# A linear-attention stage whose key-value sums and output are made node by node, with 130 columns of value, ones and low parts moving

## The chip, the cores and the metric

The kernel runs on one core of one Trainium2 chip. The metric is device time in microseconds (us); less is better. The core has a matrix engine (TensorE, PE; its weight loads are listed as PEld), VectorE (DVE), ScalarE (ACT), GpSimd (POOL) and SyncE (SP), which only issues DMAs here. PE multiplies a block of weights that it has loaded (at most 128 x 128) with a moving block of up to 512 columns, and writes to PSUM, a memory in eight banks of 2 KB per partition.

## The reference

The model has 1250 nodes of 1024 numbers. Two graph layers, an attention mixer and a feed-forward net follow one another; the change is in the mixer, up to its output projection:

```python
qkv = x @ w_qkv
q, k, v = jnp.split(qkv, 3, axis=-1)              # 16 heads of 64
# feature map: 64 -> 256 features
z = jnp.einsum('bhtd,hdf->bhtf', x, proj)
return jnp.exp(z - jnp.max(z, axis=-1, keepdims=True))
...
kv = jnp.einsum('bhtf,bhtd->bhfd', k_prime, v)    # 256 x 64 for each head
k_sum = jnp.sum(k_prime, axis=2)
z = 1.0 / (jnp.einsum('bhtf,bhf->bht', q_prime, k_sum) + 1e-06)
out = jnp.einsum('bhtf,bhfd,bht->bhtd', q_prime, kv, z)
```

## The kernel before

`stage_attention` (L975 to L1479) works on the 16 heads as 8 pairs (HP), 128 columns of the weights each. The nodes are 10 tiles of 125 (NT, M), worked on two at a time in 5 steps (STEPS); two tiles are 250 nodes (PAIR).

Numbers keep their precision as two parts: a high part is the number cast to fp32r, the low part the difference. A product of two such numbers takes three matmuls (high x high, high x low, low x high), and whatever is multiplied is first split by two engines, mostly ACT for the high and DVE for the low part.

A pair has two halves of 5 steps. In the **k half** PE projects two tiles of keys onto the features (L1394, L1395); DVE takes the maxima (L1278), ACT the exponentials (`features`, L1182) and their high part (L1189), DVE the low part (`split_k`, L1283); PE adds the keys times the values to `ps_kv` (`add_kv`, L1404: the values with a column of ones are the weights, 66 columns, and 256 features move). Between these, PE makes the q of this pair (`gemm`, L1380 to L1382: 1250 nodes in three pieces of 418 or 414). In the **q half** the same is done with queries; each tile of features is turned to features by nodes (`turn_q`, L1421, eight transposes for two tiles), split (`keep_turned`, ACT L1213, DVE L1305), and multiplied by kv (`multiply`, through `exact_product`, L131 to L133). Here PE makes the k of the next pair in between. `ps_kv` is turned once a pair (`turn_kv`, L1413). In the kv of a head the 64 columns of the other head are filled with k_sum, so a product gives numerators in one half of the partitions and each denominator 64 times in the other.

The quotient: ACT adds 1e-6 to the denominators (L1218, L1219), DVE inverts 128 x 250 of them (`divide`, L1310) and multiplies twice (L1313, L1314); POOL splits the result (`split_att`, L1121, L1123), and SP stores its parts (`store`, L1063, L1064). There is one buffer each for `att_hi` and `att_lo`; the POOL copy into it waits until all earlier stores have landed (`att_out`).

The order on each engine is written out by hand, pair by pair; pairs 1 to 6 run in a loop on PE, ACT and DVE, 1 to 5 on SP and POOL. The quotients of steps 3 and 4 are finished in the next pair's k half. SP issues the loads of the next pair (weights L1054, projection L1058, values L1067) behind the stores of those two. In the last pair the first layer's activations are loaded for a later stage (hT, L1088).

Of the kernel before, what the change touches and what calls it, by code (L numbers as in the profile page):

```python
# [974 lines left out]
def stage_attention(nc, space, w_qkv, proj, xT_hi, xT_lo, ident, v_dram, oT_hi_dram, oT_lo_dram,  # L975
                    hT_hi_dram, hT_lo_dram, next_raw, w_next):


    with ExitStack() as stack:
        m = Pool(nc, stack, "att")  # L980
        raw = {n: space.sb(f"raw_{n}", [P, KC, P], F32) for n in "qk"}
        w_hi = {n: space.sb(f"w{n}_hi", [P, KC, P], F32R) for n in "qk"}
        w_lo = {n: space.sb(f"w{n}_lo", [P, KC, P], F32R) for n in "qk"}
        headT = {n: [space.sb(f"{n}T_{h}", [P, N], F32R) for h in range(2)] for n in "qk"}
        raw_v = space.sb("raw_v", [P, NT, 2, HD], F32)
        v_hi = space.sb("v_hi", [P, NT, 2, VW], F32R)
# [8 lines left out]
        qf_hi = space.sb("qf_hi", [P, 2, 4, PAIR], F32R)  # L995
        qf_lo = space.sb("qf_lo", [P, 2, 4, PAIR], F32R)
        kvT = space.sb("kvT", [VW, 2 * NF], F32)
        kv_hi = space.sb("kv_hi", [P, 4, P], F32R)
        kv_lo = space.sb("kv_lo", [P, 4, P], F32R)
        den = space.sb("den", [P, PAIR], F32)  # L1000
        att = space.sb("att", [P, PAIR], F32)
        att_hi = space.sb("att_hi", [P, PAIR], F32R)
        att_lo = space.sb("att_lo", [P, PAIR], F32R)
        ps_g = [m.psum(f"ps_g{i}", [P, BANK]) for i in range(2)]
        ps_z = [m.psum(f"ps_z{i}", [P, BANK]) for i in range(2)]
        ps_t = [m.psum(f"ps_t{i}", [P, BANK]) for i in range(2)]
        ps_kv = m.psum("ps_kv", [P, BANK])
        ps_o = m.psum("ps_o", [P, BANK])
        raw_in = {n: m.sem(f"raw_{n}_in") for n in "qkvp"}
        h_in = m.sem("h_in")  # L1010
        w_hi_ready = {n: m.sem(f"w{n}_hi_ready") for n in "qk"}
        w_ready = {n: m.sem(f"w{n}_ready") for n in "qk"}
        pj_hi_ready = m.sem("pj_hi_ready")
        pj_ready = m.sem("pj_ready")
        g_done = {n: m.sem(f"{n}_done") for n in "qk"}
        t_hi_ready = {n: m.sem(f"{n}T_hi_ready") for n in "qk"}
        t_ready = {n: m.sem(f"{n}T_ready") for n in "qk"}
# [6 lines left out]
        kvT_ready = m.sem("kvT_ready")  # L1024
        kv_turned = m.sem("kv_turned")
# [5 lines left out]
        v_hi_ready = m.sem("v_hi_ready")  # L1031
        v_ready = m.sem("v_ready")
        out_done = m.sem("out_done")
        den_ready = m.sem("den_ready")
        inv_ready = m.sem("inv_ready")
        att_ready = m.sem("att_ready")
# [3 lines left out]
        blank = m.sem("blank")  # L1040
        held = m.sem("held")
        next_in = m.sem("next_in")
        block = stack.enter_context(nc.Block())
        half = lambda t: slice((t % 2) * M, (t % 2) * M + M)
# [3 lines left out]
        BANKS = {"q": ((0, "k", 0, 2), (1, "k", 0, 3), (0, "q", 0, 1)),  # L1048
                 "k": ((1, "q", -1, 2), (0, "q", -1, 3), (1, "k", 0, 1))}

        @block.sync
        def _(sp):
            def load_w(n, hp):
                sp.dma_start(raw[n][:, :, :], panel(w_qkv[:, OFF[n] * D:(OFF[n] + 1) * D], hp)).then_inc(raw_in[n], 16)  # L1054

            def load_p(hp):
                for r in HALVES:
                    sp.dma_start(raw_p[r, :].rearrange("d (h f) -> d h f", h=2),  # L1058
                                 proj[ds(hp * 2, 2), :, :].rearrange("h d f -> d h f")).then_inc(raw_in["p"], 16)

            def store(hp, s):
                sp.wait_ge(att_split, hp * STEPS + (s + 2))
                sp.dma_start(oT_hi_dram[ds(hp * P, P), s * PAIR:(s + 1) * PAIR], att_hi[:, :].bitcast(F32)).then_inc(att_out, 16)  # L1063
                sp.dma_start(oT_lo_dram[ds(hp * P, P), s * PAIR:(s + 1) * PAIR], att_lo[:, :].bitcast(F32)).then_inc(att_out, 16)  # L1064

            def load_v(hp):
                sp.dma_start(raw_v[0:M, :, :, :], v_dram[:, ds(hp * P, P)].rearrange("(t p) (h d) -> p t h d", p=M, h=2)  # L1067
                             ).then_inc(raw_in["v"], 16)

            def pair(hp, first=False, last=False, after_next=True):  # L1070
                if not first:
                    for s in (STEPS - 2, STEPS - 1):
                        store(hp - 1, s)
                if not last:
                    sp.wait_ge(w_ready["q"], hp + 1)
                    load_w("q", hp + 1)
                    sp.wait_ge(pj_ready, hp + 1)
                    load_p(hp + 1)
                    sp.wait_ge(v_ready, hp + 1)
                    load_v(hp + 1)  # L1080
                if after_next:
                    sp.wait_ge(w_ready["k"], hp + 2)
                    load_w("k", hp + 2)
                if last:
                    sp.wait_ge(g_done["q"], HP * CT)
                    for part, dram in ((xT_hi, hT_hi_dram), (xT_lo, hT_lo_dram)):
                        for k in range(KC):
# [176 lines left out]
        def _(dve):  # L1264
# [90 lines left out]
            for n in "kq":  # L1355
                split_w(n, 0)
# [801 lines left out]
```

## Time and profile before

| what | value |
|---|---|
| median of 3 runs | 1727.71 us (1723.55 to 1729.51) |
| the profiled execution | 1724.69 us |
| its span | 1722.5 us |
| PE busy | 1465.1 us, 85% of the span |
| DVE busy | 844.4 us, 49% |
| ACT busy | 573.1 us, 33% |
| POOL busy | 167.8 us, 10% |
| the attention stage | from 594.6 to 1157 us of the span |

Busy shares are means over stages with different limits; the rows further down are of the attention stage. A matmul's own duration there overlaps the next one's, so the time that a matmul takes of a stream is read from start to start. "<-" in a wait names the engine and line that released it. The granted clock (PEclk) is the share of full speed that TensorE was given.

### The profile page before, as it was taken

What the parts mean: (1) busy time and instruction counts of PE and PEld (TensorE: products, weight loads), DVE (VectorE), ACT (ScalarE), POOL (GpSimd) and SP (SyncE); (2) the same over time, 40 slices, a digit from 0 to 9 for tenths busy, and PEclk for the clock granted to TensorE, in tenths of its full rate; (3) what the DMA queues carried; (4) which work ended last, traced back from release to release, by engine and by line L of the source; (5) the groups of instructions that cost most, each with busy time, mean ns of one, the idle gap of its engine ahead of it and who ended that gap; (6) DMA issues with size and microseconds to landing.
All of it is one profiled execution on the core that took longest, in us unless ns stands there. A gap on an engine that the chain in (4) does not pass through costs nothing. (4 is left out here: it accounts for less than half of the span.)

```text
span 1722.5 us, 26302 instructions
## 1 busy us (share of the span) xinstructions
PE 1465.1 (85%) x9720; PEld 1367.7 (79%) x9720; DVE 844.4 (49%) x1589; ACT 573.1 (33%) x1237; POOL 167.8 (10%) x151
## 2 busy tenths in 40 slices
PE   5674999998989598988988998749999999589856
PEld 4563889997989597887887888749999999567633
DVE  5853724222221257787787787642020211169966
ACT  2133731111121245555565565521011111110143
POOL 0000000000000012112112111110000000044302
PEclk9896999998999799999999999869999999889979
DMA  7131152222140430211211210539111100498553
GB/s 208 23 77 19 33 184 72 87 83 75 65 131 16 141 92 25 59 55 33 62 52 35 63 49 26 202 112 192 39 43 45 36 18 15 143 258 222 158 120 119
DMA packets 144292, 150.16 MB, mean 87 GB/s; under 512 B 42228, under 2 KB 127668, under 8 KB 143842
## 3 DMA queue, kind: packets, MB, share of 16 engines
q1 hardware_dynamic: 144223, 149.23, 30.6%
q8 instruction: 45, 0.74, 0.2%
q14 instruction: 24, 0.20, 0.0%
HBM read 99.89 MB, written 49.31 MB: 87 GB/s over the span
## 5 line engine op out<-in xcount | busy, mean ns | idle before, releaser
L1182 ACT ACTIVATE att_feat<-att_ps_z,att_neg_max 125x256 f32<-125x256 f32 x320 | 130.0, 472 | 124.0 <-DVE att_neg_max L1278 105.7
L1278 DVE TENSOR_REDUCE att_neg_max<-att_ps_z 125x2 f32<-125x512 f32 x160 | 103.1, 685 | 36.5 <-PE att_ps_z L1395 35.0
L131 PE MATMUL sage_ps_p<-graph_wide_hi,turned_hi 128*125 128x256 f32 x320 | 93.1, 291 | 12.3 <-DVE sage_p_lo L836 10.3
L1584 DVE TENSOR_TENSOR sage_mid<-sage_ps_s,sage_mean 125x256 f32<-125x256 f32 x40 | 17.0, 424 | 176.4 <-ACT sage_mean L1556 174.9
L131 PE MATMUL sage_ps_p<-sage_wn_hi,turned_hi 128*125 128x256 f32 x320 | 90.6, 283 | 12.6 <-DVE sage_wn_lo L1568 12.6
L131 PE MATMUL att_ps_o<-att_qf_hi,att_kv_hi 128*128 128x250 f32 x160 | 51.1, 319 | 54.0 <-DVE att_qf_lo L1305 49.6
L1617 PE MATMUL sage_ps_a<-sage_p_hi,sage_adj 125*125 125x256 f32 x400 | 96.4, 281 | 0.0
L1619 PE MATMUL sage_ps_a<-sage_p_lo,sage_adj 125*125 125x256 f32 x400 | 96.3, 281 | 0.0
L132 PE MATMUL sage_ps_p<-graph_wide_lo,turned_hi 128*125 128x256 f32 x320 | 92.5, 289 | 0.0
L133 PE MATMUL sage_ps_p<-graph_wide_hi,turned_lo 128*125 128x256 f32 x320 | 92.2, 288 | 0.0
L132 PE MATMUL sage_ps_p<-sage_wn_lo,turned_hi 128*125 128x256 f32 x320 | 90.4, 282 | 0.0
L133 PE MATMUL sage_ps_p<-sage_wn_hi,turned_lo 128*125 128x256 f32 x320 | 90.2, 282 | 0.0
L131 PE MATMUL sage_ps_s<-sage_ws_hi,turned_hi 128*125 128x256 f32 x320 | 90.0, 281 | 0.0
L133 PE MATMUL sage_ps_s<-sage_ws_hi,turned_lo 128*125 128x256 f32 x320 | 89.9, 281 | 0.0
L132 PE MATMUL sage_ps_s<-sage_ws_lo,turned_hi 128*125 128x256 f32 x320 | 89.8, 281 | 0.0
L1380 PE MATMUL att_ps_g<-turned_hi,att_wk_hi 128*128 128x418 f32 (+1 forms) x192 | 70.7, 368 | 20.6 <-DVE att_wk_lo L1267 20.6
L131 PE MATMUL mix_ps_x<-mix_w_hi,mix_o_hi 128*125 128x512 f32 x160 | 66.6, 416 | 23.6 <-DVE mix_w_lo L1757 19.5
L960 PE MATMUL sage_ps_n<-graph_adj,sage_p_lo 125*128 125x418 f32 (+1 forms) x240 | 84.5, 352 | 0.0
L131 PEld LDWEIGHTS att_ps_o<-att_qf_hi,att_kv_hi 128*128 128x128 f32 x160 | 32.8, 205 | 65.1 <-issue 36.3
L958 PE MATMUL sage_ps_n<-graph_adj,sage_p_hi 125*128 125x418 f32 (+1 forms) x240 | 84.4, 352 | 0.0
L1283 DVE TENSOR_TENSOR att_k_lo<-att_feat,att_k_hi 125x512 fp32r<-125x512 f32 x80 | 57.7, 736 | 45.1 <-ACT att_k_hi L1189 44.6
L1556 ACT ACTIVATE sage_mean<-sage_ps_a,all_inv_col 125x256 f32<-125x256 f32 x40 | 19.0, 475 | 179.7 <-PE sage_ps_a L1619 179.7
(268 smaller groups left out, 4518.6 us busy)
## 6 DMA issues: line engine op xcount, KB each, us to landing
sage_raw_f<-in_L_ffn_w SPq DMA_DIRECT2D x16, 512.0 KB
adj_dram<-graph_adj SPq DMA_DIRECT2D x1, 5468.8 KB
sage_adj<-adj_dram SPq DMA_DIRECT2D x5, 1093.8 KB
att_raw_v<-v SPq DMA_DIRECT2D x8, 625.0 KB
oT_hi<-att_att_hi SPq DMA_DIRECT2D x40, 125.0 KB, 1.7
oT_lo<-att_att_lo SPq DMA_DIRECT2D x40, 125.0 KB, 1.8
turned_hi<-hT_hi SPq DMA_DIRECT2D x8, 625.0 KB
turned_lo<-hT_lo SPq DMA_DIRECT2D x8, 625.0 KB
```

The source lines that it names most:

```text
L131: pe.matmul(out, lh, rh, start=first, stop=False)
L132: pe.matmul(out, lh, rl, start=False, stop=False)
L133: last = pe.matmul(out, ll, rh, start=False, stop=final)
L958: pe.matmul(ps_n[t][:, 0:WIDTH[t]], p_hi[0:M, a, at], adj[0:M, a, cols(t)], start=(a == 0), stop=False)
L960: last = pe.matmul(ps_n[t][:, 0:WIDTH[t]], p_lo[0:M, a, at], adj[0:M, a, cols(t)], start=False, stop=(a == NT - 1))
L1182: last = nc.scalar.activation(feat[0:M, t % 2, h * NF:(h + 1) * NF], ps_z[t % 2][0:M, h * NF:(h + 1) * NF], ACT.Exp, bias=neg_max[0:M, t % ...
L1278: nc.vector.tensor_reduce(neg_max[0:M, t % 2, :], ps_z[t % 2][0:M, :].rearrange("p (h f) -> p h f", h=2), AX_X, ALU.max, negate=True).then ...
L1283: nc.vector.tensor_tensor(k_lo[0:M, t % 2, :], feat[0:M, t % 2, :], k_hi[0:M, t % 2, :].bitcast(F32), ALU.subtract).then_inc(k_ready, 1)
L1380: pe.matmul(out, w_hi[n][:, k, :], xT_hi[:, k, cols(t)], start=(k == 0), stop=False)
L1556: nc.scalar.activation(mean[0:M, t % 2, :], ps_a[t % 2][0:M, 0:PW], ACT.Copy, scale=inv_col[0:M, t:t + 1]).then_inc(mean_ready, 1)
L1617: pe.matmul(ps_a[t % 2][0:M, 0:PW], adj[0:M, a, tile(t)], p_hi[0:M, a, :], start=(a == 0), stop=False)
L1619: last = pe.matmul(ps_a[t % 2][0:M, 0:PW], adj[0:M, a, tile(t)], p_lo[0:M, a, :], start=False, stop=(a == NT - 1))
```

## The change

`stage_attention` alone is written anew; what it computes stays.

- **Values**: one array `vv` holds value (64), one, low value (64), zero: 130 columns (VW). In `add_kv` a 125 x 128 block of keys (high, then low part) is the weight and the 130 columns move; kv comes out with the features on the partitions, high and low products side by side, and no turn is needed. `sum_kv` (DVE) adds the two sides, `keep_kv` (ACT) and `split_kv` (DVE) split them.
- **Product**: in `multiply`, for each tile, the turned features are the weight (125 nodes) and 130 columns of kv move; nodes are on the partitions, and each node's denominator is one column. `sum_out` (DVE) adds the sides, `invert` (DVE) takes the reciprocal of 125 x 4, `normalise` (POOL) multiplies, `turn_out` (PE) turns the quotient, `keep_out` (ACT, then DVE) splits it from PSUM.
- **Gemm**: q and k are made two tiles (250 nodes) at a time, 24 matmuls a step, in two parts around the turn and the product. Weights and projection have two buffers. Of PSUM's banks `ps_g`, `ps_t`, `ps_o` and a new `ps_a` have one each, `ps_kv` two; a step's gemm waits until the q or k of the step before is out of `ps_g`.
- **Order**: no loops; each engine's order is written anew.

```diff
             def store(hp, s):
-                sp.wait_ge(att_split, hp * STEPS + (s + 2))
...
+                sp.wait_ge(att_split, hp * STEPS + s + 1)
+                for part, dram in ((att_hi, oT_hi_dram), (att_lo, oT_lo_dram)):
+                    sp.dma_start(dram[hp * P:(hp + 1) * P, s * PAIR:(s + 1) * PAIR], part[:, :].bitcast(F32)
+                                 ).then_inc(att_out, 16)
...
+            for hp in range(HP):
+                if hp + 1 < HP:
+                    if hp:
+                        sp.wait_ge(g_done, step("k", hp, 0))
+                    load_w("q", hp + 1)
+                    if hp:
+                        sp.wait_ge(z_done, hp * 2 * NT)
+                    load_p(hp + 1)
+                    sp.wait_ge(v_ready, hp + 1)
+                    load_v(hp + 1)
+                if hp + 2 < HP:
+                    sp.wait_ge(g_done, step("q", hp, 0))
+                    load_w("k", hp + 2)
+                if hp:
+                    for s in (2, 3, 4):
+                        store(hp - 1, s)
...
+            def normalise(hp, s):
+                n = hp * STEPS + s
+                pool.wait_ge(inv_ready, n + 1)
+                if n:
+                    pool.wait_ge(o_turned, n)
+                nc.gpsimd.tensor_tensor(att[0:M, :, :], both[0:M, n % 2, :, 0:HD],
+                                        inv[0:M, :].unsqueeze(2).to_broadcast([M, 4, HD]), ALU.mult).then_inc(normed, 1)
...
+            def keep_out(hp, s):
+                n = hp * STEPS + s
+                act.wait_ge(o_turned, n + 1)
+                if n:
+                    act.wait_ge(att_out, 32 * n)
+                nc.scalar.copy(att_hi[:, :], ps_a[:, 0:PAIR]).then_inc(att_hi_ready, 1)
...
+                    if hp and s == 0:
+                        keep_turned(hp - 1, NT - 2)
+                    if hp and s < 3:
+                        keep_out(hp - 1, 2 + s)
+                    features("k", hp, 2 * s)
+                    keys_hi(hp, 2 * s)
+                    if hp and s == 0:
+                        keep_turned(hp - 1, NT - 1)
+                    features("k", hp, 2 * s + 1)
+                    keys_hi(hp, 2 * s + 1)
+                    keep("q", hp, s)
...
+            def sum_kv(hp):
+                dve.wait_ge(kv_added, (hp + 1) * NT)
+                for h in range(2):
+                    last = nc.vector.tensor_reduce(kv[:, 2 * h:2 * h + 2, :], ps_kv[:, h, 0:2 * VW].rearrange(
+                        "p (c l w) -> p c w l", c=2, l=2), AX_X, ALU.add)
+                last.then_inc(kv_summed, 1)
...
+            def sum_out(hp, t):
+                n = hp * STEPS + t // 2
+                dve.wait_ge(out_done, hp * NT + t + 1)
+                if n >= 2:
+                    dve.wait_ge(normed, n - 1)
+                nc.vector.tensor_reduce(both[0:M, n % 2, 2 * (t % 2):2 * (t % 2) + 2, :], ps_o[0:M, 0:2 * VW].rearrange(
+                    "p (h l w) -> p h w l", h=2, l=2), AX_X, ALU.add).then_inc(summed, 1)
...
+            def invert(hp, s):
+                n = hp * STEPS + s
+                dve.wait_ge(summed, 2 * n + 2)
+                nc.vector.tensor_scalar(den[0:M, :], both[0:M, n % 2, :, HD], EPS_Z, None, ALU.add).then_inc(den_ready, 1)
+                dve.wait_ge(den_ready, n + 1)
+                if n:
+                    dve.wait_ge(normed, n)
+                nc.vector.reciprocal(inv[0:M, :], den[0:M, :]).then_inc(inv_ready, 1)
...
+            def keep_out(hp, s):
+                dve.wait_ge(att_hi_ready, hp * STEPS + s + 1)
+                nc.vector.tensor_tensor(att_lo[:, :], ps_a[:, 0:PAIR], att_hi[:, :].bitcast(F32), ALU.subtract).then_inc(att_split, 1)
...
+                    if hp and s < 3:
+                        keep_out(hp - 1, 2 + s)
...
+                out = bank_of(n, hp, s)[:, 0:PAIR]
+                hi, lo = w_hi[n][hp % 2], w_lo[n][hp % 2]
+                for k in range(first, last):
+                    pe.matmul(out, hi[:, k, :], xT_hi[:, k, two_tiles(s)], start=(k == 0), stop=False)
+                    pe.matmul(out, hi[:, k, :], xT_lo[:, k, two_tiles(s)], start=False, stop=False)
+                    end = pe.matmul(out, lo[:, k, :], xT_hi[:, k, two_tiles(s)], start=False, stop=(k == KC - 1))
...
+                for f in range(FB):
+                    h, c = divmod(f, 2)
+                    out = ps_kv[:, h, c * VW:(c + 1) * VW]
+                    at = slice(f * P, (f + 1) * P)
+                    pe.matmul(out, k_hi[0:M, t % 2, at], vv[0:M, t, h, :], start=(t == 0 and c == 0), stop=False,
+                              skip_group_check=True)
+                    last = pe.matmul(out, k_lo[0:M, t % 2, at], vv[0:M, t, h, :], start=False, stop=(t == NT - 1),
+                                     skip_group_check=True)
                 last.then_inc(kv_added, 1)
...
+                if n:
+                    pe.wait_ge(summed, n)
+                for f in range(FB):
+                    h, c = divmod(f, 2)
+                    out = ps_o[0:M, h * VW:(h + 1) * VW]
+                    pe.matmul(out, qf_hi[:, t % 2, f, :], kv_r[:, f, :], start=(c == 0), stop=False)
+                    last = pe.matmul(out, qf_lo[:, t % 2, f, :], kv_r[:, f, :], start=False, stop=(c == 1))
                 last.then_inc(out_done, 1)
...
+            def turn_out(hp, s):
+                n = hp * STEPS + s
+                pe.wait_ge(normed, n + 1)
+                if n:
+                    pe.wait_ge(att_split, n)
+                for i in range(2):
+                    last = pe.transpose(ps_a[:, i * M:(i + 1) * M],
+                                        att[0:M, 2 * i:2 * i + 2, :].rearrange("p h d -> p (h d)"), ident[0:M, 0:M])
+                last.then_inc(o_turned, 1)
...
+                    gemm("q", hp, s, 0, KC // 2)
+                    if hp and s == 0:
+                        turn_q(hp - 1, NT - 1)
+                        multiply(hp - 1, NT - 2)
+                    gemm("q", hp, s, KC // 2, KC)
+                    if hp and s < 2:
+                        turn_out(hp - 1, 3 + s)
+                    if hp and s == 0:
+                        multiply(hp - 1, NT - 1)
...
+                    if s:
+                        turn_q(hp, 2 * s - 2)
+                    project("q", hp, 2 * s)
+                    project("q", hp, 2 * s + 1)
```

SP's order, from the first stores of a pair's second quotient on. Before (in the loop; `oT` is the output, `raw_` a load of the next pair):

```order
L1063 DMA oT_hi<-att_att_hi 128x250
L1064 DMA oT_lo<-att_att_lo 128x250
L1075 REGISTER_ALU
L1054 ISA
L1054 DMA att_raw_q<-in_L_mix_w_qkv 128x8x128
L1058 ISA
L1058 DMA att_raw_p<-in_L_mix_proj 64x2x256 x2
L1067 DMA att_raw_v<-v 125x10x128
```

The two stores on top are those of step 4, the last of the pair; those of step 3 stand right before. In the changed kernel, at the start of pair 1, the two on top are those of step 1:

```order
L1090 DMA oT_hi<-att_att_hi 128x250
L1090 DMA oT_lo<-att_att_lo 128x250
L1074 DMA att_raw_q_6549<-in_L_mix_w_qkv 128x8x128
L1079 DMA att_raw_p_6555<-in_L_mix_proj 64x2x256 x2
L1083 DMA att_raw_v<-v 125x10x128
L1074 DMA att_raw_k_6544<-in_L_mix_w_qkv 128x8x128
L1090 DMA oT_hi<-att_att_hi 128x250
L1090 DMA oT_lo<-att_att_lo 128x250
L1090 DMA oT_hi<-att_att_hi 128x250
L1090 DMA oT_lo<-att_att_lo 128x250
```

The stores of steps 2, 3 and 4 have moved behind the four loads.

ACT's order before, k half in the loop, end of step 0 and step 1 (L1182 exponentials, L1189 high part of the keys, L1168 high part of q, L1218 and L1219 denominators):

```order
L1182 ACTIVATE att_feat<-att_ps_z,att_neg_max 125x256 x2
L1189 CAST att_k_hi<-att_feat 125x512
L1182 ACTIVATE att_feat<-att_ps_z,att_neg_max 125x256 x2
L1189 CAST att_k_hi<-att_feat 125x512
L1168 CAST att_qT_6545<-att_ps_g 64x418
L1168 CAST att_qT_6546<-att_ps_g 64x418
L1218 ACTIVATE att_den<-att_ps_o 64x250
```

Nothing here waits for a store. In the changed kernel, k half of pair 1, from the end of step 0 into step 1 (L1193 exponentials, L1202 high part of the keys, L1179 high part of q, L1223 high part of the turned quotient):

```order
L1193 ACTIVATE att_feat<-att_ps_z,att_neg_max 125x256 x2
L1202 CAST att_k_hi<-att_feat 125x512
L1179 CAST att_qT_6557<-att_ps_g 64x250
L1179 CAST att_qT_6558<-att_ps_g 64x250
L1223 CAST att_att_hi<-att_ps_a 128x250
L1193 ACTIVATE att_feat<-att_ps_z,att_neg_max 125x256 x2
L1202 CAST att_k_hi<-att_feat 125x512
L1193 ACTIVATE att_feat<-att_ps_z,att_neg_max 125x256 x2
L1202 CAST att_k_hi<-att_feat 125x512
```

L1223 is new on ACT: before, POOL made this part. It stands ahead of the exponentials of its step. It waits for `att_out`, as POOL's copy did.

## Rows read from the trace of the kernel before

**Rows 1.** Stretches: us, busy us (count) of PE, PEld, DVE, ACT, POOL; PEclk; DMA share; GB/s.
```profile
616.40:678.73 62.33, 55.73 (x378) 53.24 (x376) 44.27 (x68) 37.98 (x87) 11.32 (x11) 1.00 0.12 31
743.95:771.81 27.86, 26.43 (x175) 25.29 (x174) 22.08 (x32) 16.81 (x37) 3.54 (x4) 1.00 0.19 53
771.81:809.15 37.34, 31.53 (x218) 29.35 (x217) 27.69 (x43) 20.81 (x53) 9.77 (x10) 1.00 0.17 47
...
1005.40:1071.37 65.97, 59.78 (x391) 56.77 (x389) 49.75 (x74) 37.75 (x89) 11.98 (x13) 0.97 0.15 41
1071.37:1098.37 27.00, 26.14 (x174) 25.70 (x173) 21.51 (x31) 17.05 (x38) 3.66 (x4) 0.98 0.07 21
1098.37:1157.00 58.63, 30.55 (x157) 28.58 (x156) 28.01 (x42) 19.09 (x49) 5.55 (x10) 0.66 0.51 197
```

**Rows 2.** Waits of PE, 712.8 to 973.5: us in total, times, longest.
```profile
PE att_ps_o L131 <- DVE att_qf_lo L1305: 21.2, 16, 1.8
```

**Rows 3.** Timeline of PE: start us, us, then the instruction.
```profile
709.65 0.35 PE L1381 MATMUL att_ps_g<-turned_lo,att_wk_hi 128*128 128x418 f32 x1
...
711.94 0.35 PE L1381 MATMUL att_ps_g<-turned_lo,att_wk_hi 128*128 128x418 f32 x1
...
779.34 1.02 PE L1421 MATMUL att_ps_t<-all_ident,att_feat 125*128 125x125 f32 x8
780.12 0.43 PE L1380 MATMUL att_ps_g<-turned_hi,att_wk_hi 128*128 128x418 f32 x1
...
784.49 0.29 PE L132 MATMUL att_ps_o<-att_qf_lo,att_kv_hi 128*128 128x250 f32 x1
...
785.67 0.28 PE L133 MATMUL att_ps_o<-att_qf_hi,att_kv_lo 128*128 128x250 f32 x1
```

**Rows 4.** Line 929 (graph stage): ns min/median/max, first to last start, weights and moving block.
```profile
L929 PE MATMUL sage_ps_p<-all_ident,sage_inv_row x10: 242/243/263, 294.1 to 295.1; 1*125 1x1 f32 x10
```

**Rows 5.** Groups by line: busy us, mean ns | idle before; two rows of ACT's timeline.
```profile
L1278 DVE TENSOR_REDUCE att_neg_max<-att_ps_z 125x2 f32<-125x512 f32 x160 | 103.1, 685 | 36.5 <-PE att_ps_z L1395 35.0
...
L1310 DVE RECIPROCAL att_den<-att_den 128x250 f32<-128x250 f32 x40 | 68.4, 1709 | 4.3 <-ACT att_den L1219 3.9
...
L1314 DVE TENSOR_TENSOR att_att<-att_ps_o,att_den 64x250 f32<-64x250 f32 x40 | 16.9, 423 | 0.6
...
L1123 POOL TENSOR_TENSOR att_att_lo<-att_att,att_att_hi 128x250 fp32r<-128x250 f32 x40 | 33.2, 830 | 3.2
...
836.66 0.83 ACT L1182 ACTIVATE att_feat<-att_ps_z,att_neg_max 125x256 f32<-125x256 f32 x2
...
838.05 1.02 ACT L1168 CAST att_qT<-att_ps_g 64x414 fp32r<-64x414 f32 x2
```

**Rows 6.** Loads of a pair: SP's timeline, then stretches, columns as in rows 1.
```profile
830.53 0.41 SPq L1054 DMA_DIRECT2D att_raw_q<-in_L_mix_w_qkv  x1
...
843.00:844.00 1.00, 0.74 (x8) 0.75 (x9) 0.00 (x0) 0.38 (x3) 0.75 (x1) 1.00 0.27 78
844.00:857.00 13.00, 10.75 (x73) 9.99 (x71) 10.73 (x18) 7.18 (x20) 4.16 (x4) 1.00 0.00 0
```

**Rows 7.** Landing of stores (last number, us) at 857 and 1119; SP's timeline; a stretch.
```profile
oT_hi<-att_att_hi SPq DMA_DIRECT2D x1, 125.0 KB, 1.8
...
oT_hi<-att_att_hi SPq DMA_DIRECT2D x1, 125.0 KB, 6.2
...
1098.56 4.14 SPq L1088 DMA_DIRECT2D turned_hi<-hT_hi  x8
...
1119.70:1124.50 4.80, 4.80 (x28) 4.71 (x28) 1.33 (x3) 0.94 (x3) 0.00 (x0) 0.64 1.02 415
...
1153.56 0.33 SPq L1063 DMA_DIRECT2D oT_hi<-att_att_hi  x1
```

**Rows 8.** Two stretches around a wait of the product, columns as in rows 1.
```profile
1000.20:1003.90 3.70, 1.91 (x15) 1.58 (x14) 3.59 (x7) 1.72 (x4) 2.56 (x3) 1.00 0.11 35
1003.90:1007.30 3.40, 3.40 (x19) 3.40 (x18) 1.88 (x4) 1.91 (x4) 0.00 (x0) 0.50 0.11 37
```

More of the change, by code:

```diff
@@ L1070, in pair @@
[L1070 to L1087, printed above, removed]
-                            sp.dma_start(part[:, k, :].bitcast(F32), dram[k * P:(k + 1) * P, :]).then_inc(h_in, 16)
-                for s in range(STEPS - 2):
-                    store(hp, s)
+                    sp.dma_start(raw_p[hp % 2][r, :].rearrange("d (h f) -> d h f", h=2),
+                                 proj[2 * hp:2 * hp + 2, :, :].rearrange("h d f -> d h f")).then_inc(raw_in["p"][hp % 2], 16)
@@ L1131, in split_v @@
+                nc.gpsimd.tensor_copy(vv[0:M, :, :, 0:HD], raw_v[0:M, :, :, :]).then_inc(v_hi_ready, 1)
                 pool.wait_ge(v_hi_ready, hp + 1)
[L1132 to L1147 removed]
@@ L1248, in pair @@
-                keep_turned(hp, NT - 2)
-                keep_turned(hp, NT - 1)
-            for n in "kq":
-                act.wait_ge(raw_in[n], 16)
-                nc.scalar.copy(w_hi[n][:, :, :], raw[n][:, :, :]).then_inc(w_hi_ready[n], 1)
-            split_p(0)
-            for t in range(CT):
-                keep("k", 0, t)
-            pair(0, first=True)
-            with act.Fori(1, HP - 1) as hp:
-                pair(hp)
-            pair(HP - 1, last=True)
-            denominators(HP - 1, STEPS - 1)
+                    if hp + 1 < HP:
+                        keep("k", hp + 1, s)
@@ L1360, in _ @@
-            split_w("k", 1)
-            pair(0, first=True)
-            with dve.Fori(1, HP - 1) as hp:
-                pair(hp)
-            pair(HP - 1, last=True)
-            for s in (STEPS - 2, STEPS - 1):
-                divide(HP - 1, s)
+                        sum_out(hp, 2 * s - 2)
+                    if s >= 3:
+                        keep_out(hp, s - 3)
+                    if hp + 1 < HP:
+                        keep("k", hp + 1, s)
+            last = HP - 1
+            sum_out(last, 7)
@@ L1368, in _ @@
+            invert(last, 3)
+            keep_turned(last, NT - 2)
+            keep_turned(last, NT - 1)
+            keep_out(last, 2)
+            sum_out(last, 8)
+            sum_out(last, 9)
+            invert(last, 4)
+            keep_out(last, 3)
+            keep_out(last, 4)
         @block.tensor
         def _(pe):
-            def gemm(n, hp, first, count, start_up=False):
-                for u in range(first, first + count):
-                    t, k = divmod(u, KC)
-                    bank, whose, ahead, c = BANKS[n][t]
-                    if u == 0:
-                        pe.wait_ge(w_ready[n], hp + 1)
-                    if k == 0 and not (start_up and whose == "q"):
-                        pe.wait_ge(t_ready[whose], hp * (2 * CT) + 2 * (ahead * CT + c))
-                    out = ps_g[bank][:, 0:WIDTH[t]]
-                    pe.matmul(out, w_hi[n][:, k, :], xT_hi[:, k, cols(t)], start=(k == 0), stop=False)
-                    pe.matmul(out, w_hi[n][:, k, :], xT_lo[:, k, cols(t)], start=False, stop=False)
-                    last = pe.matmul(out, w_lo[n][:, k, :], xT_hi[:, k, cols(t)], start=False, stop=(k == KC - 1))
-                    if k == KC - 1:
-                        last.then_inc(g_done[n], 1)
@@ L1407, in add_kv @@
[L1407 to L1422 removed]
+                pe.wait_ge(k_ready, hp * NT + t + 1)
```

536 lines of the change are left out of this document (251 added, 285 removed).

## The prediction, made blind

> **What bounds the kernel now.** I read the stretches of the attention stage first, since the change touches that stage alone. It runs from 594.6 to 1157 us; a pair of heads takes 65.2 us in the loop, pair 0 62.33, pair 6 (outside the loop) 65.97 [rows 1]. A k half (27.86) and the q half behind it (37.34) make one pair. In the k half TensorE (PE) is busy 26.43 of 27.86 us: it is the bound there. In the q half it is busy 31.53 of 37.34, VectorE (DVE) 27.69, ScalarE (ACT) 20.81. The reader is to see a slack of 1.4 us in one half and 5.8 in the other. What fills it, the list of waits says: in the four pairs from 712.8 to 973.5 us the product waits 21.2 us for DVE's low part of the turned features, 5.3 a pair, once in each of the steps 1 to 4 of a q half [rows 2]. So the q half is a chain PE turn, ACT copy, DVE difference, PE product; the k half is PE's own work.
>
> **PE's work in a pair, before and after.** From start to start, in the timeline: a matmul of 418 columns (13 in 2.29 us) .191, of 250 (11 in 1.18) .118; eight transposes, each a weight load of 128 columns and 125 moving, start within .78 us, .10 each [rows 3]. Before: gemm 144 x .19 = 27.4; projections (256 columns) 80 x .118 = 9.4; kv 60 and products 60 at .118, 7.1 each; turns 40 x .10 = 4.0; sum 55.0.
>
> After, the 130 columns are a size that no row shows. By columns alone, the slope between 418 and 250 gives .191 - 288 x .00043 = .066. But each of these matmuls has a weight load of its own, 128 columns (keys) or 125 (turned features), and ten matmuls of one column with 125-column loads start 1.0 us apart in all, .111 each [rows 4]; the transposes say .10. I take .111, since that row has nearly no columns moving and still costs so much. Then: gemm 24 a step, 10 steps, 240 x .118 = 28.3; projections 9.4; kv 80 x .111 = 8.9; products 80 x .111 = 8.9; turns 4.0; the quotient's turns 10 x .10 = 1.0; sum 60.5. The change gives PE 5.5 us more in a pair, although fewer columns move: eight loads replace six in a tile's keys, and 80 matmuls 60 in the products.
>
> The Trainium skill ("TensorE: Matmul & The Clock Gate", section "Back-to-back issue gap") gives about 81 ns for each matmul in a stream of loads and matmuls of 128 columns. By it 160 matmuls would be 4.8 us a pair cheaper than by .111; the rows here at .10 to .111 speak against it [rows 3, 4].
>
> **What goes from DVE, ACT and POOL.** The reciprocal of 128 x 250 (1.709 us, 40 of them) becomes one of 125 x 4, the two products of .423 go to POOL as one of 125 x 256, ACT's two denominators go. In their place DVE sums 260 numbers to 130 twice a step (no row: .423 for 250 elements below, .685 for a reduction of 512 above; I take .43, as half as many elements as the reduction's), and takes the quotient's difference from PSUM. POOL's product stands near its .830 for 128 x 250 [rows 5]; 3 us lie between it and the turn that needs it, which hides it, and 0.8 a step come back if it doesn't.
>
> **The q half.** In a step: turn .43, projection .94, half a gemm 1.4, turn .43, product .89, half a gemm 1.4, quotient's turn .2, product .89: 6.6, and .2 for the wait on DVE's difference. The turn's copy and difference now stand behind 1.4 us of gemm and half a step of other work, so the 5.3 us wait goes. Late next is PE itself. Steps 5.8 + 6.4 + 6.6 + 6.8 + 6.8 = 32.4, against 37.34: **-4.9**.
>
> **The k half.** Here four orders meet. SP now issues the next pair's loads (q weights, projection twice, values, k weights) ahead of stores 2, 3 and 4; before, stores 3 and 4 went first. ACT copies the quotient's high part to its only buffer at the *head* of steps 0, 1 and 2, and that copy waits for all earlier stores to have landed. PE's turn of the next quotient waits for DVE's low part of the one before. Behind ACT's waiting copy stand the exps and key copies of two tiles; DVE's maxima and PE's projections and kv wait for those.
>
> What the loads cost: in the pair at 830.53 they are issued from there, and the DMA queues are busy until 844 (.27 of the engines just before, nothing after): 13.4 us [rows 6]. Before, nothing waited for them. A store alone lands in 1.8 us; one issued behind the eight hT loads, while these fill the queues, lands in 6.2 [rows 7]. The nearest reading is that a store's packets stand behind those issued before.
>
> With t = 0 at the k half's start, the loads issued at -0.2 are through at 13.2. Store 2 is issued at 6.7 and lands some 1.2 behind them, 14.4. ACT comes to copy 3 at 8 and passes at 14.8; then two tiles of exps and key copies, 1.39 each [rows 5], 17.6; DVE's differences of keys and quotient, 18.8; PE stood at turn 4 since 13.3 (a first step of 7.8 with 1.2 of wait, a second of 5.5) and goes on at 19.1. Copy 4 waits for store 3 in turn: issued 18.8, landed 20.8, exps to 24.3, a further 1.6 of wait. Three steps of 5.5 are left: 35.7. One more price: behind a stretch of 3.70 us in which PE was busy for 1.91, its granted clock was .50 over the next 3.40, PE busy in all of them [rows 8]: half their work lost, 1.7 for one such fall. That makes 37.4; I take 37.0, because the half speed falls partly on other waits: **+9.1** against 27.86. Bounds: if the stores land freely, the half is PE's 5 x 5.5 + 2.8 + .5 = 30.8 (+2.9); if copy 4 is held as long as copy 3, 41 (+13).
>
> **Sum.** Pairs 1 to 5: 5 x (9.1 - 4.9) = +21. Pair 6 has one load less in front of its stores: +1.5. Pair 7's k half has no loads: 30.2 against 27.0, +3.2. Pair 0 has no quotients in its k half: 59.0 against 62.33, -3.3. Pair 7's q half, which has no gemm, runs from 1098.37 to the last store's issue at 1153.56, 55.2 [rows 1, 7], as a chain in which each product waits for the reciprocal; after, a step is turn, copy, difference, product, sum, inversion, some 6.1, with one wait for a store behind the hT loads (issued from 1098.56, still filling the queues at 1124.5): 45, **-10.5**. The sum is +11.9 from the profiled execution's 1724.69, so 1736.6; that execution is 3.0 below the median of the runs shown, and the forecast for the median is 1738.
>
> Writing the loops out is priced at nothing: pair 6, outside the loop, takes 65.97 where the loop takes 65.2 [rows 1]; bounds -.7 to +.8 a pair. Double buffers of weights cost the engines nothing; what they allow is the early load order counted above.
>
> **Rivals.**
> A. The stores are not held by the loads. Then a pair is 32.4 + 30.8 = 63.2, -2.0, six times -12, pair 0 -3.3, pair 7 -7.3: 1728 - 22.6 = 1705. For it speaks that the loads' use of the DMA engines near their end is .27 [rows 6]; against it the 6.2 behind hT [rows 7], which were denser (1.02 of the engines).
> B. The load does not bound 130 columns (.066 to .081): 160 x .03 to .045 less, -4.8 to -7.2 a pair where PE is the bound. The hold in the k half stays, so about -4 a pair in eight: 1706. By the skill's 81 ns alone it would be this one. No row shows less than .10.
> C. On the other side: DVE's sums. One `ps_o` bank serves all products, so each waits for the sum of the one before, and one `ps_t` for all turns. At .69 to .85 a sum and hand-overs of .2 a q step grows by .5 to .7 at each of four steps: +2 a pair, +16 beside the hold: 1754. It decides where a sum takes over .6. For it: DVE is busy 27.69 of 37.34 already [rows 1].
> D. The hold is shorter: copy 4 finds its store landed (-1.6) and the clock does not fall (-1.3 of the 37.0). Then a k half is 34.1, +6.2, and the sum 5 x (6.2 - 4.9) + 1.5 + 3.2 - 3.3 - 10.5 = -2.6: 1725, no change that can be told. For it: that fall is one case, and the stage's halves stand at 1.00 as means though they hold waits of up to 1.8 [rows 1, 2, 8].
>
> **How the numbers follow.** Forecast .43 (its own range 1732 to 1748), A .20, B .08, C .19, D .10. A change within 0.3%, some 5 us, is about what a measurement of this kernel cannot tell from none. Slower: .9 x .43 + C less a little = .55; same: D and the forecast's lower edge, .15; faster: A, B and a rest, .30. The range leaves out A's and B's lower part and C's upper: 1700 to 1762.
>
> **What would show it.** Right: in the second step of a k half ACT's copy of the quotient waits 6 us for SP's store, and PE's turn about 5.5 for DVE's low part; a k half near 37 and a q half near 32.4; the store behind the loads lands in over 6 us; 130-column matmuls .10 to .11 apart; a granted clock below full in the middle of k halves, where before it is 1.00 [rows 1]; the last q half near 45. Wrong: stores that land in 2 us beside the loads (A), spacings of .07 (B), or PE waiting for DVE's sums in every q step (C).

## The result

The changed kernel takes 1784.11 us (median of 4 runs, 1782.35 to 1785.94), the kernel before, timed beside it, 1726.22: a ratio of 1.0335 (95% interval 1.0312 to 1.0357). It is slower, as forecast, but by 58 us and not by 12: the time lies outside the range of 1700 to 1762.

Stretches of the changed kernel, columns as in [rows 1]: first a k half and the q half behind it (pair 4), then that k half cut in four.

```profile
912.09:952.24 40.15, 33.16 (x252) 32.67 (x250) 21.47 (x41) 18.20 (x42) 3.25 (x4) 0.87 0.28 70
952.24:987.65 35.41, 33.08 (x284) 32.14 (x283) 26.66 (x51) 18.84 (x46) 5.80 (x5) 1.00 0.04 14
...
912.09:919.50 7.41, 6.48 (x57) 6.17 (x56) 6.17 (x13) 5.06 (x11) 0.61 (x1) 1.00 0.65 163
919.50:931.30 11.80, 5.76 (x50) 5.57 (x50) 3.85 (x9) 3.71 (x9) 2.63 (x3) 0.94 0.39 92
931.30:940.40 9.10, 9.08 (x44) 9.10 (x45) 3.84 (x7) 3.08 (x7) 0.00 (x0) 0.51 0.17 54
940.40:952.24 11.84, 11.84 (x106) 11.84 (x104) 7.62 (x13) 6.35 (x15) 0.00 (x0) 1.00 0.01 3
```

The k half has grown from 27.86 to 40.15, the q half has shrunk only from 37.34 to 35.41 [rows 1]. Inside the k half, PE is busy for half of the 11.80 us behind 919.50; in the next 9.10 it is busy throughout, but at a granted clock of .51 it starts 44 matmuls.

The k halves of pairs 1 to 5 are not alike. The longest and the shortest:

```profile
758.75:800.96 42.21, 34.12 (x251) 33.63 (x250) 21.39 (x41) 17.96 (x42) 3.25 (x4) 0.84 0.24 66
...
838.60:876.63 38.03, 30.68 (x251) 30.17 (x250) 21.30 (x41) 18.20 (x42) 3.25 (x4) 0.91 0.30 74
```

The hold, in timelines of the changed kernel (quotient 2 is that of step 2 of the pair before, and so on): SP (the last load and the store of quotient 2 behind it), POOL, ACT, DVE, PE.

```profile
913.78 5.83 SPq L1074 DMA_DIRECT2D att_raw_k<-in_L_mix_w_qkv  x1
919.65 1.79 SPq L1090 DMA_DIRECT2D oT_hi<-att_att_hi  x1
921.49 0.43 SPq L1090 DMA_DIRECT2D oT_lo<-att_att_lo  x1
...
925.43 1.04 POOL L1132 CAST att_wk_hi<-att_raw_k 128x1024 fp32r<-128x1024 f32 x1 [2.39 <-DMA att_raw_k<-in_L_mix_w_qkv]
...
926.98 0.37 ACT L1223 CAST att_att_hi<-att_ps_a 128x250 fp32r<-128x250 f32 x1 [8.65 <-DMA oT_lo<-att_att_lo]
...
928.77 0.69 DVE L1294 TENSOR_TENSOR att_k_lo<-att_feat,att_k_hi 125x512 fp32r<-125x512 f32 x1 [6.82 <-ACT att_k_hi L1202]
...
930.76 0.41 DVE L1333 TENSOR_TENSOR att_att_lo<-att_ps_a,att_att_hi 128x250 fp32r<-128x250 f32 x1
...
931.32 0.65 PE L1476 MATMUL att_ps_a<-all_ident,att_att 125*128 125x125 f32 x2 [6.06 <-DVE att_att_lo L1333]
```

The last load, of the k weights, is there at 925.43, when POOL's copy of them starts. The store of quotient 2, issued behind it, lands some 1.5 us later and releases ACT's copy of quotient 3 (8.65 us of wait). Behind that follow exponentials and keys, DVE's differences, and PE's turn of quotient 4 (6.06 of wait). The first part of this store took 4.4 us from issue to landing; that of the next quotient, issued at 931.20 without loads ahead of it, took 1.7:

```profile
oT_hi<-att_att_hi SPq DMA_DIRECT2D x1, 125.0 KB, 4.4
...
oT_hi<-att_att_hi SPq DMA_DIRECT2D x1, 125.0 KB, 1.7
```

Over the stage, from the list of waits (us in total, times, longest):

```profile
ACT att_att_hi L1223 <- DMA oT_lo<-att_att_lo: 85.9, 21, 9.7
...
PE att_ps_a L1476 <- DVE att_att_lo L1333: 44.6, 17, 6.7
...
PE att_ps_g L1413 <- DVE att_kT L1284: 15.2, 8, 2.3
```

The last row, a wait for the next pair's keys to leave `ps_g`, was not in the forecast. It arises in the second step of the q halves of pairs 0 to 5 (2.3 us each; pair 6, which splits no k weights, waits 1.1). DVE, POOL and PE there, in pair 4:

```profile
957.17 3.51 DVE L1272 TENSOR_TENSOR att_wk_lo<-att_raw_k,att_wk_hi 128x1024 fp32r<-128x1024 f32 x1
960.60 0.42 DVE L1306 TENSOR_TENSOR att_kv_r<-att_kv,att_kv_r 128x260 fp32r<-128x260 f32 x1
961.05 0.86 DVE L1284 TENSOR_TENSOR att_kT<-att_ps_g,att_kT 64x250 fp32r<-64x250 f32 x2
...
956.89 2.71 POOL L1140 TENSOR_TENSOR att_vv<-att_raw_v,att_vv 125x1280 fp32r<-125x1280 f32 x1
...
961.97 0.38 PE L1413 MATMUL att_ps_g<-turned_hi,att_wk_hi 128*128 128x250 f32 x1 [2.28 <-DVE att_kT L1284]
```

DVE's split of the k weights stands ahead of what PE waits for, and takes 3.51 us. In the kernel before the same instruction (L1267) takes 1.225, as its line there shows (min/median/max in ns):

```profile
L1267 DVE TENSOR_TENSOR att_wk_lo<-att_raw_k,att_wk_hi x8: 1224/1225/1227, 599.7 to 1018.0; 128x1024 fp32r<-128x1024 f32 x8
```

### The profile page after: what moved, and what is told of

Same layout as the page of the kernel before. It is cut to its first block and busy times, and to the rows that moved or that the text cites. A ratio compares the mean times of both kernels' runs of the same rounds, so it can differ in the third digit from the quotient of the medians.

```text
span 1781.9 us, 27892 instructions
## 1 busy us (share of the span) xinstructions
PE 1524.6 (86%) x10856; PEld 1438.9 (81%) x10856; DVE 829.3 (47%) x1724; ACT 567.0 (32%) x1229; POOL 135.0 (8%) x111
## 5 line engine op out<-in xcount | busy, mean ns | idle before, releaser
L1193 ACT ACTIVATE att_feat<-att_ps_z,att_neg_max 125x256 f32<-125x256 f32 x320 | 133.5, 473 | 83.5 <-DVE att_neg_max L1289 83.5
L1413 PE MATMUL att_ps_g<-turned_hi,att_wk_hi 128*128 128x250 f32 x304 | 89.6, 295 | 35.0 <-DVE att_wk_lo L1272 20.3
L1289 DVE TENSOR_REDUCE att_neg_max<-att_ps_z 125x2 f32<-125x512 f32 x160 | 107.4, 686 | 17.2 <-PE att_ps_z L1427 15.2
L1413 PE MATMUL att_ps_g<-turned_hi,att_wq_hi 128*128 128x250 f32 x320 | 95.7, 299 | 0.5 <-DVE att_kT L1284 0.5
L1414 PE MATMUL att_ps_g<-turned_lo,att_wq_hi 128*128 128x250 f32 x320 | 93.1, 291 | 0.0
L1415 PE MATMUL att_ps_g<-turned_hi,att_wq_lo 128*128 128x250 f32 x320 | 93.1, 291 | 0.0
L1413 PEld LDWEIGHTS att_ps_g<-turned_hi,att_wk_hi 128*128 128x128 f32 x304 | 59.2, 195 | 36.8 <-DVE att_wk_lo L1272 20.7
L1414 PE MATMUL att_ps_g<-turned_lo,att_wk_hi 128*128 128x250 f32 x304 | 86.6, 285 | 0.0
```

The source lines that it names most:

```text
L1193: last = nc.scalar.activation(feat[0:M, t % 2, h * NF:(h + 1) * NF], ps_z[t % 2][0:M, h * NF:(h + 1) * NF], ACT.Exp, bias=neg_max[0:M, t % ...
L1289: nc.vector.tensor_reduce(neg_max[0:M, t % 2, :], ps_z[t % 2][0:M, :].rearrange("p (h f) -> p h f", h=2), AX_X, ALU.max, negate=True).then ...
L1413: pe.matmul(out, hi[:, k, :], xT_hi[:, k, two_tiles(s)], start=(k == 0), stop=False)
L1414: pe.matmul(out, hi[:, k, :], xT_lo[:, k, two_tiles(s)], start=False, stop=False)
L1415: end = pe.matmul(out, lo[:, k, :], xT_hi[:, k, two_tiles(s)], start=False, stop=(k == KC - 1))
```

## The experiments

Theory T names two causes: the store that stands behind the load burst and holds PE by way of ACT, with the half clock behind the stop; and DVE's order in the q half. Its main rival L says that PE simply has more work, bound by weight loads. Each ratio is to the kernel before, timed beside the run on the same chip.

**Stores ahead of the loads.**

```diff
             for hp in range(HP):
+                if hp:
+                    for s in (2, 3, 4):
+                        store(hp - 1, s)
                 if hp + 1 < HP:
...
-                if hp:
-                    for s in (2, 3, 4):
-                        store(hp - 1, s)
```

> The changed kernel, with SP's stores of steps 2, 3 and 4 of a pair put back ahead of the next pair's four loads; all else as it is. Theory T (ACT's copy of the quotient waits for a store that stands behind the loads, PE stops for about 6 us, and its clock falls behind the stop): ACT's wait of 8.7 us for the store goes to under 2, the k half falls from 40.2 to about 31, the granted clock stays at 1.00 in it, and the time falls by 6 x 8.5 to about 1733. Rival L (the pair is long because 130-column matmuls are bound by their weight loads and PE has more of them): the k half loses at most 2 us, and the time stays over 1770.

Measured: 1795.53 us, ratio to before 1.039 (1.0367 to 1.0412). Slower than the change itself, against both theories. The trace says why: ACT's longest wait for a store is now 4.5 us, but the loads come late, and DVE's split of the q weights, in step 2 of the k half, waits for them with its maxima queued behind. DVE's list of waits in pairs 1 to 5 (five times, 31.9 us), and one place of its timeline:

```profile
DVE att_wq_lo L1272 <- POOL att_wq_hi L1132: 31.9, 5, 7.8
```

```profile
948.08 1.23 DVE L1272 TENSOR_TENSOR att_wq_lo<-att_raw_q,att_wq_hi 128x1024 fp32r<-128x1024 f32 x1 [5.87 <-POOL att_wq_hi L1132]
```

The hold went from one engine's queue to another's. Theory T's 1733 was missed by 62 us, since it took for granted that the loads could come later at no cost; what it says of ACT's wait is not refuted. The run with the splits moved too (below) is the fair test.

**DVE's split of the k weights later.**

```diff
                         sum_kv(hp)
-                        if hp + 2 < HP:
-                            split_w("k", hp + 2)
                         split_kv(hp)
...
                         keep("k", hp + 1, s)
+                    if s == 4 and hp + 2 < HP:
+                        split_w("k", hp + 2)
```

> The changed kernel, with DVE's split of the k weights (2.9 to 3.5 us) moved from the first step of a q half, where it stands ahead of the kv's split and of the keys' low part out of ps_g, to the last step. Theory T: the gemm of the second step no longer waits 2.3 us for those keys; q halves fall from 35.4 to about 33.2 in pairs 0 to 5, the time by some 13 to 15, to about 1770; k halves stay at 40. Rival L: the q half is PE's own work and stays within 0.5 us; the time within 4 us of 1784.

Measured: 1768.23, 1.0254 (1.0208 to 1.0300), and q halves of 34.3, so half of the 2.3 us. PE still waits 1.13 for the keys, since now DVE's split of the kv takes 2.08 us, beside POOL's difference of the values:

```profile
944.36 2.08 DVE L1306 TENSOR_TENSOR att_kv_r<-att_kv,att_kv_r 128x260 fp32r<-128x260 f32 x1 [0.67 <-ACT att_kv_r L1208]
...
943.45 2.71 POOL L1140 TENSOR_TENSOR att_vv<-att_raw_v,att_vv 125x1280 fp32r<-125x1280 f32 x1
...
947.39 0.38 PE L1413 MATMUL att_ps_g<-turned_hi,att_wk_hi 128*128 128x250 f32 x1 [1.13 <-DVE att_kT L1284]
```

The 16 us are not all from this. The q halves of pairs 0 to 5 gave 10 of them, part of it since the clock no longer fell in pairs 0 and 2. The k halves did not all stay at 40: pair 4's took 37.14 at a clock of .95, pair 6's 33.64 at 1.00 where the changed kernel has 36.50 at .91.

**PE kept busy in its wait.**

```diff
+                    if hp and s == 1:
+                        for i in range(50):
+                            pe.matmul(ps_t[:, 0:VW], w_hi["q"][hp % 2][:, i % KC, :], xT_hi[:, i % KC, 0:VW],
+                                      start=True, stop=True)
                     if hp and s < 2:
                         turn_out(hp - 1, 3 + s)
```

> The changed kernel, with 50 matmuls of 130 columns (their result in ps_t is used by nothing) in front of the turn of quotient 4, where PE waits 6 us in each k half from pair 1 on: the wait stays, but PE is busy in it. Theory T (the half clock behind the stop costs 4.4 us a k half): granted clock 1.00 through the k half, step 2 of it 5.6 instead of 9.6 us or, where copy 4's wait for its store shows then, up to 7; k half 36 to 38, time down by 15 to 26, to 1758 to 1769. Rival D (step 2 is slow because ACT's and DVE's work comes late behind the hold): step 2 stays over 9 us with PE waiting in it, the time stays at 1784 or goes up by what the 50 matmuls overrun.

Measured: 1781.38, 1.0321 (1.0302 to 1.0340): the total gains less than expected, but the k halves are clear. One of them, with the stretch behind the turn as the second row:

```profile
912.60:924.70 12.10, 11.27 (x100) 11.14 (x100) 3.85 (x9) 3.71 (x9) 2.64 (x3) 1.00 0.38 88
924.70:933.80 9.10, 9.08 (x79) 9.10 (x80) 6.31 (x11) 3.81 (x9) 0.00 (x0) 1.00 0.17 56
```

Behind the idle PE, 9.10 us held 44 matmuls; behind the busy one they hold 79, at a clock of 1.00. Four of the six k halves take 35.4 to 36.4 in place of 40.15 (the other two 37.6 and 41.5, the latter with a half clock behind an earlier wait). So the half clock costs some 4 us of each, which refutes the rival D of this expectation, that ACT's and DVE's late work makes the stretch slow. The total gains little, since pair 7, which has no hold, pays the 50 matmuls (35.35 against 29.83) and q halves came out .7 us longer in the mean of pairs 1 to 5.

**Both orders at once.** The first two edits together.

> The edits of the first two together: stores ahead of the loads, and DVE's split of the k weights in the last step of the q half. Theory T: both gains add, k half about 31, q half about 33, time about 1718, which is a little below the kernel before. Rival L: not under 1750. If the gains share one cause, less than their sum is left, 1725 or more.

Measured: 1781.76, 1.0308 (1.0284 to 1.0331). The q half falls to 32.7 in pairs 1 to 4, and from pair 1 on PE has no wait for the keys. There DVE's split of the kv starts just ahead of POOL's difference, and takes .43:

```profile
876.92 0.43 DVE L1306 TENSOR_TENSOR att_kv_r<-att_kv,att_kv_r 128x260 fp32r<-128x260 f32 x1 [0.48 <-ACT att_kv_r L1208]
...
877.11 2.80 POOL L1140 TENSOR_TENSOR att_vv<-att_raw_v,att_vv 125x1280 fp32r<-125x1280 f32 x1
```

The k half is 42, with the new hold on DVE, so theory T's 1718 was missed by 64.

**Stores first, and no split that waits for a load in a k half.** Both edits above, and on DVE (on ACT likewise for the projection):

```diff
-                    if s == 2 and hp + 1 < HP:
-                        split_w("q", hp + 1)
-                    if s == 3 and hp + 1 < HP:
-                        split_p(hp + 1)
                 for s in range(STEPS):
...
                         keep("k", hp + 1, s)
+                    if s == 2 and hp + 1 < HP:
+                        split_w("q", hp + 1)
+                    if s == 3 and hp + 1 < HP:
+                        split_p(hp + 1)
```

> The changed kernel with three orders changed: SP's stores of steps 2 to 4 ahead of the loads; DVE's split of the next q weights, and ACT's and DVE's split of the next projection, moved from steps 2 and 3 of the k half into steps 2 and 3 of the q half; DVE's split of the k weights into its step 4. The run with the stores first alone was slower, since DVE, waiting for the now later q weights in step 2 of the k half, held its maxima for 10 us. Theory T (a wait for the load burst stands at the head of an engine that PE needs, whichever it is): with no split waiting for loads in a k half it falls to 31 at a clock of 1.00, the q half to 32.7 as in the run with both edits, a pair is 63.7, the time about 1706 to 1714, below the kernel before (1726.6). Rival L (PE's added work): pair not under 68, time not under 1740.

Measured: 1726.17, 1.0003 (0.9988 to 1.0019): 58 us back, and 12 short of the expectation. k halves are 30.6 to 32.5, q halves 33.8. Once in most halves PE now waits .7 to .8 for ACT's exponentials, behind a split that stands ahead of the maxima on DVE. Over the stage:

```profile
PE att_ps_t L1453 <- ACT att_feat L1193: 12.7, 22, 1.3
```

Rival L is refuted: PE does the same matmuls.

**Two buffers for each part of the turned quotient.** No order is touched.

```diff
-        att_hi = space.sb("att_hi", [P, PAIR], F32R)
+        att_hi = two("att_hi", [P, PAIR], F32R)
...
-                if n:
-                    act.wait_ge(att_out, 32 * n)
+                if n >= 2:
+                    act.wait_ge(att_out[n % 2], 32 * (n // 2))
```

> The changed kernel with two buffers for the high and two for the low part of the turned quotient, a semaphore for the stores of each; every order stays, SP's loads ahead of the stores too. Theory T: copy 3 no longer waits for store 2, copy 4 waits for it about 1 us; PE's 6 us wait and the half clock behind it go; k half 31 to 32.5, q half as it is at 35.4, the time 1784 - 6 x 8 = about 1735. Rival: if the loads hold back something else too (the split of the weights in step 2), k half over 36 and the time over 1760.

Measured: 1723.23, 0.9981 (0.9967 to 0.9994), 12 us better than expected. A k half and a q half:

```profile
880.93:910.75 29.82, 28.89 (x252) 28.55 (x250) 21.75 (x41) 18.42 (x42) 3.26 (x4) 1.00 0.36 94
910.75:946.23 35.48, 33.14 (x284) 32.19 (x283) 26.72 (x51) 18.89 (x46) 5.82 (x5) 1.00 0.04 14
```

All k halves from pair 1 to 7 are 29.8, at a full clock. With the slow stretches behind it, this one wait was worth 61 us. In the q halves the wait for the keys stays, 2.3 each.

**Half the columns.** The kernel leaves out the products of low part with low part: each matmul with a low part as the weight moves 66 columns. In the sums of keys and values:

```diff
-                    last = pe.matmul(out, k_lo[0:M, t % 2, at], vv[0:M, t, h, :], start=False, ...
+                    last = pe.matmul(out[:, 0:HD + 2], k_lo[0:M, t % 2, at], vv[0:M, t, h, 0:HD + 2], start=False, ...
```

> The changed kernel; in add_kv and multiply the matmul with the low part of the keys or of the turned features moves 66 columns in place of 130 (the low x low products are left out), so half of the 160 matmuls of a pair move half the columns. If the weight load bounds a matmul of so few columns, they still start .10 to .113 apart and the time stays within 5 us of 1784. If the columns bound it, the 80 matmuls are .028 shorter by the slope between 418 and 250 columns, 2.2 us a pair, and the time is 1766 or less.

The product is changed likewise. Measured: 1786.52, 1.0344 (1.0316 to 1.0371). A product of the changed kernel, first and last of eight matmuls, and one of this run (eight, four of them of 66 columns):

```profile
972.87 0.30 PE L1466 MATMUL att_ps_o<-att_kv_r,att_qf_hi 128*125 128x130 f32 x1
...
973.66 0.27 PE L1467 MATMUL att_ps_o<-att_kv_r,att_qf_lo 128*125 128x130 f32 x1
```

```profile
971.34 0.30 PE L1467 MATMUL att_ps_o<-att_kv_r,att_qf_hi 128*125 128x130 f32 x1
...
972.10 0.31 PE L1470 MATMUL att_ps_o<-att_kv_r,att_qf_hi 128*125 128x130 f32 x1
```

Seven spacings take .79 and .76 us: .113 and .109 each. The columns of half the matmuls are halved, and the spacing and the time are nearly the same: the columns do not set it. The weight load, which every one of these matmuls has, is what is left; a fixed cost of a matmul beside its load was not told apart from it.

**The kernel before, with the loads ahead of its stores.**

```diff
-                if not first:
-                    for s in (STEPS - 2, STEPS - 1):
-                        store(hp - 1, s)
                 if not last:
                     sp.wait_ge(w_ready["q"], hp + 1)
...
                     load_w("k", hp + 2)
+                if not first:
+                    for s in (STEPS - 2, STEPS - 1):
+                        store(hp - 1, s)
```

> The kernel before, with SP's loads of the next pair issued ahead of the stores of steps 3 and 4 of the pair before, as the changed kernel has it; nothing else. Theory T (the order costs only where the waiting copy stands ahead of work that PE needs; here POOL waits, and DVE's product into att is a step later): k halves stay under 29, the time within 6 us of 1726.6. Rival O (the order by itself costs, by contention or by the chain through att): the time rises by 20 or more.

Measured: 1726.55, ratio 1.0000 (0.9982 to 1.0019). Its POOL now has the same wait:

```profile
POOL att_att_hi L1121 <- DMA oT_lo<-att_att_lo: 57.6, 5, 11.6
```

Five waits behind a store, of up to 11.6 us, and no time lost: in the kernel before, the order alone costs nothing. In the changed kernel it costs, where the waiting copy stands on an engine that PE needs.

**Two buffers, and DVE's split moved; then POOL's split of the values moved as well.** The second edit:

```diff
-                if hp + 1 < HP:
-                    split_v(hp + 1)
                 for s in (0, 1, 2):
                     normalise(hp, s)
+                    if s == 0 and hp + 1 < HP:
+                        split_v(hp + 1)
```

> Two buffers for the parts of the turned quotient, and DVE's split of the k weights moved from the first to the last step of the q half. In the run with that move alone the q half fell by 1.1 and not by 2.3, since DVE's split of the kv now stood beside POOL's difference of the values and took 2.08 in place of .43 us. Theory T: k half 29.8 as with two buffers alone, q half 34.3, the time 1723 - 6 x 1.1 = 1716. Rival: the q half goes to 33 or less, 1708.

> As the run before, and POOL's split of the next values moved from ahead of the first quotient's product to behind it, two steps later, where DVE is in step 2. Theory T (a DVE difference that runs beside POOL's subtraction takes some 2.3 us longer, whichever it is): DVE's split of the kv takes .43, PE does not wait for the keys in step 1, q half 32.7 to 33.2 unless the collision holds up another step; time 1704 to 1710, below both kernels. Rival: the collision only moves, q half 34 or more, 1716 or more.

Measured: 1718.98, 0.9954 (0.9935 to 0.9972), with q halves of 34.3; and 1709.46, 0.9899 (0.9876 to 0.9921), with 33.2. The q halves are as theory T has it, and DVE's split of the kv takes .43 again in the second run. The k halves are not: 30.55 in both and not 29.8. At the end of the q half DVE's split of the k weights delays the next maxima, and PE waits for exponentials at the head of each k half. In the second run, over pairs 1 to 6:

```profile
PE att_ps_t L1456 <- ACT att_feat L1195: 4.1, 6, 0.7
```

**Two buffers, and POOL's split alone moved.**

> Two buffers, and POOL's split of the values moved as in the run before, while DVE's split of the k weights stays in the first step of the q half. Theory T (the 3.5 us of that split are 1.2 of its own and 2.3 of collision with POOL): it takes 1.22, PE's wait of 2.3 us for the keys goes, q half 33 or less, time about 1708. Rival S (the split takes 3.5 by its own reading of DRAM-loaded data or by its place): it stays at 3.5, q half 35.4, time 1723.

Measured: 1702.80, 0.9854 (0.9829 to 0.9879), the best of all, 24 us below the kernel before and 5 better than expected. DVE's line (ns), and a pair's halves:

```profile
L1274 DVE TENSOR_TENSOR att_wk_lo<-att_raw_k,att_wk_hi x8: 1224/1226/1226, 598.3 to 963.7; 128x1024 fp32r<-128x1024 f32 x8
```

```profile
865.98:895.80 29.82, 28.89 (x251) 28.59 (x250) 21.74 (x41) 18.41 (x42) 3.26 (x4) 1.00 0.37 94
895.80:928.93 33.13, 33.06 (x284) 32.13 (x283) 24.42 (x51) 18.89 (x46) 5.75 (x5) 1.00 0.05 15
```

The split takes 1.226 again in its old place, and PE is busy for 33.06 of the q half's 33.13 us. Rival S is refuted. Against the run before it (1709.46), the k halves of 29.82 in place of 30.55 are 4 of the 7 us; the rest was not traced.

## Why the prediction was right in direction and wrong in size

| term | forecast | measured | missing in all |
|---|---|---|---|
| k half, pairs 1 to 5 | 37.0 | 40.15 (mean) | 15.8 |
| q half, pairs 1 to 5 | 32.4 | 35.9 (mean) | 17.5 |
| pair 6 | 67.5 | 70.8 | 3.3 |
| pair 0 | 59.0 | 65.04 | 6.0 |
| pair 7, k half | 30.2 | 29.8 | -0.4 |
| pair 7, q half to the stage's end | 48.1 | 50.8 | 2.7 |

These 45 us on top of the forecast's 12 are the stage's 57.

- **The hold: right.** The loads were to be through 13.2 us into the k half, copy 3 to pass at 14.8 and PE to go on at 19.1. In pair 4 it was 13.3 (925.43 less 912.09), 14.9 and 19.2. The sign "lands in over 6 us" did not show (4.4 for the first part of the store), since the store was issued .9 later than forecast; it still landed behind the loads. Rival A fell with that. The two-buffer run shows that this wait is the cause.
- **The clock: the step that failed in the k half.** "1.7 for one such fall" was read from a stretch behind a short wait [rows 8], and 1.3 of it taken. Behind a stop of 6 us the granted clock was .51 for 9.1 us, some 4.5 of work lost. The half of 40.15 is the 29.8 of the two-buffer run, 6.1 of stop, and 4.3 that are left for the clock. The forecast's 37.0 has 29.8 (a first step of 7.8 and four of 5.5), 5.8 and 1.3 in their place, so the clock makes 3.0 of the missing 3.15. The 1.6 for copy 4 is named in the forecast but not in its sum (19.1 and three steps of 5.5 are 35.6), and rival D takes it off all the same; with PE kept busy the half was 36.4, so that wait cost PE next to nothing.
- **The q half: the step that failed was "double buffers of weights cost the engines nothing".** The order that goes with them puts DVE's split of the k weights in front of the keys that the next gemm needs, and beside POOL's split of the values. No instruction was added, but the one moved took 3.51 in place of 1.225, PE waited 2.3, and in pairs 0 and 2 the clock fell behind that too (.95 in the half). The prediction had named PE itself as next to be late; it was DVE. With the collision gone the q half is 33.13, near the 32.4 of the sum.
- **PE's work: right.** 130 columns at .113 against .111, and rival B fell. The 81 ns that the prediction cited from the Trainium skill ("TensorE: Matmul & The Clock Gate", "Back-to-back issue gap") did not show. Without holds the k half is 29.8 against the bound of 30.8.
- **DVE's sums: right.** `sum_out` takes 424 ns, forecast .43; rival C fell.
- **Pair 7's q half** gained 7.8 of the 10.5 us; why not the rest was not traced. A slip beside this: 1736.6 and the 3.0 named there are 1739.6, not 1738.

So the new arithmetic, with a second buffer for each part of the quotient and one split moved, is 24 us faster than the kernel before; two waits turned that into a loss of 58.

## What to carry to other kernels

When a wait moves to another engine, ask what stands behind it in that engine's queue: POOL bore 11.6 us behind a store at no cost, ACT's 8.65 stopped PE. Price a stop of PE with the slow stretch behind it, read behind a stop of about the same length, and give it a range: behind stops of 5.9 to 6.7 us the k halves took 38.0 to 42.2. For each moved instruction look also at what the neighbouring engine does in that moment, since a duration from the old place may not hold in the new one.

## What was not expected of the hardware

- PE idle for 6.06 us was followed by 9.1 us at a granted clock of .51 (1.2 GHz); 50 matmuls of no use in the gap kept it at 1.00. Stops of much the same length did not cost the same: the k half behind a stop of 6.43 us had a mean clock of .91, that behind 6.13 one of .83.
- A DVE difference of two operands that both lie in SBUF, and not in PSUM, and that starts during POOL's subtraction takes far longer: 3.51 for 1.225 us, and 2.08 for .43. POOL's ran from 956.89 to 959.60, DVE's from 957.17 to 960.68; it ended 1.08 behind POOL's, nearly its own duration (the other ended .28 behind, of .43). Where DVE started first, in the run with both orders changed, its .43 stayed and POOL's took 2.80. The Trainium skill ("SBUF — State Buffer", "SBUF: two separate sides") has an exclusive lock for a pair of ports, which the one that starts first holds for its whole instruction; the trace agrees. What POOL's own operands contribute was not tried.
